# Experts' outputs weighted at eviction and added to two arrays of token sums by accumulating scatters, in place of a combination by gathers

**Profiler page.** One profiled execution on the slowest core, in us unless ns is written; L12 is line 12 of the kernel. 1 busy time (PEld: TensorE's weight loads), 2 busy tenths in 40 slices (PEclk: granted clock), 3 DMA queues, 4 the chain that ended last, 5 costly groups with the idle time before them and its releaser, 6 DMA issues. The chain is left out here.

```text
span 5152.4 us, 74855 instructions
## 1 busy us (share of the span) xinstructions
PE 4323.6 (84%) x25312; PEld 1910.0 (37%) x25312; DVE 3603.6 (70%) x7745; ACT 2676.0 (52%) x5363; POOL 1428.0 (28%) x2104
## 2 busy tenths in 40 slices
PE   4999999999999999999999999999999927999200
PEld 1333333333333333333333333333333216888100
DVE  4887877778787878787878787878786623444344
ACT  0665656565656565656555555555565704555000
POOL 3222323232322223222323232323232220000576
PEclk8999999999999999999999999999999958999655
DMA  4453535353535344444444444444444255555454
GB/s 89 96 87 72 105 70 105 70 105 71 104 78 97 81 94 88 87 98 81 98 82 96 79 97 78 97 79 97 79 102 70 59 147 169 165 165 167 136 149 142
DMA packets 383867, 519.60 MB, mean 101 GB/s; under 512 B 74422, under 2 KB 246072, under 8 KB 383544
## 3 DMA queue, kind: packets, MB, share of 16 engines
q1 hardware_dynamic: 308472, 399.92, 35.4%
q0 software_dynamic: 54272, 102.97, 8.5%
q10 hardware_dynamic: 20800, 12.58, 1.0%
HBM read 308.80 MB, written 187.46 MB: 96 GB/s over the span
## 5 line engine op out<-in xcount | busy, mean ns | idle before, releaser
L619 ACT ACTIVATE prob<-scores 128x512 f32<-128x512 f32 (+3 forms) x4352 | 2146.0, 561 | 1364.1 <-PE scores L434 1354.1
L772 DVE TENSOR_REDUCE pmx<-ring 128x1 f32<-128x512 f32 (+1 forms) x3328 | 1987.9, 663 | 124.5 <-PE ring L512 109.2
L434 PE MATMUL scores<-stacks 98*128 98x512 bf16 (+3 forms) x4352 | 1266.7, 368 | 32.2 <-ACT prob L619 21.9
L456 PE MATMUL outs<-prob,vt 128*32 128x512 f32 x8704 | 1091.2, 574 | 1.8 <-POOL prob L955 1.8
L512 PE MATMUL ring<-stacks 96*128 96x512 bf16 x3072 | 970.5, 388 | 51.8 <-DVE pmx L772 48.4
L434 PEld LDWEIGHTS scores<-stacks 98*128 98x128 bf16 (+1 forms) x4352 | 338.6, 99 | 1209.5 <-ACT prob L619 695.2
L772 DVE TENSOR_REDUCE mc<-ring 128x1 f32<-128x128 f32 (+3 forms) x1024 | 432.5, 482 | 156.8 <-PE ring L529 155.1
L512 PEld LDWEIGHTS ring<-stacks 96*128 96x128 bf16 x3072 | 299.8, 98 | 476.4 <-DVE pmx L772 226.4
L1023 POOL TENSOR_TENSOR split<-rest,split 128x512 bf16<-128x512 f32 (+1 forms) x224 | 218.3, 975 | 886.9 <-DVE split L847 886.6
L844 DVE SCALAR_TENSOR_TENSOR rest<-ring,bcol,split 128x512 f32<-128x512 f32 (+1 forms) x224 | 153.1, 684 | 290.0 <-ACT split L653 288.5
L955 POOL TENSOR_SCALAR_AFFINE_SELECT prob<-prob 128x512 f32<-128x512 f32 x256 | 163.1, 637 | 684.2 <-ACT prob L619 681.7
(11 more groups left out here) (155 smaller groups left out, 4002.6 us busy)
## 6 DMA issues: line engine op xcount, KB each, us to landing
stacks<-scratch_parts SPq DMA_DIRECT2D x768, 128.0 KB, 6.2
stacks<-scratch_parts SPq DMA_DIRECT2D x384, 136.1 KB, 9.8
scratch_parts<-split SPq DMA_DIRECT2D x64, 768.0 KB, 4.8
e_xin<-scratch_slots SPq DMA_DIRECT2D x160, 256.0 KB, 2.8
scratch_outs<-e_yo SPq DMA_DIRECT2D x160, 256.0 KB, 2.2
scratch_parts<-split SPq DMA_DIRECT2D x32, 816.8 KB, 5.0
num<-oc POOLq DMA_DIRECT2D x256, 64.0 KB, 2.5
den<-scratch_inverses POOLq DMA_DIRECT2D x64, 256.0 KB, 6.5
```

The costliest lines, as they stand in the source:

```text
L434: eng.matmul(ps[0:m, k, q0:T], kst[g][0:KR + 2, j, k0:k0 + m], qst[g][0:KR + 2, j, qc + q0:qc + T], start=True, stop=True).then_inc(scored ...
L456: mm = eng.matmul(po[32 * j:32 * j + 32, q0:T], vt[ch][0:m, VW * vi + VE * hl:VW * vi + VE * hl + 32], prob[0:m, n % 2, j, q0:T], start=kt ...
L619: eng.activation(prob[0:m, n % 2, j, q0:T], ps[0:m, i % SB, q0:T], ACT.Exp, scale=SCALE).then_inc(exped.sem, 1)
L772: eng.tensor_reduce(dst, src, AX.X, ALU.max).then_inc(free_of(part, it), 1)
```

**Timings so far.**

| | us |
|---|---|
| median of 3 runs | 5141.52 |
| lowest and highest | 5141.29, 5149.16 |
| the profiled execution's own time | 5154.13 |
| its span in the profile | 5152.4 |
| stage of attention and routing, from the start to | about 4226 |
| expert stage, tables and fills | 4234 to 4282 |
| expert stage, 160 groups | 4282 to about 4797 |
| combination | 4798 to 5152 |

**Computes.**

```python
x = x + tanh(g_xattn) * attention(layernorm(x), ctx)
xf = layernorm(x)                                # 8192 tokens x 256
scores = softmax(xf @ Wg)                        # 32 experts
weights, indices = top_k(scores, 4)
y = zeros_like(xf)
for e in range(32):
    tok = tokens that chose e, at most C = 4 * 32768 / 32 of them
    y = y.at[tok].add(swiglu(xf[tok], W1[e], W2[e], W3[e]) * w[tok, e])
z = swiglu(xf, Ws1, Ws2, Ws3)                    # the shared layer
out = x + tanh(g_ffn) * (y + z)
```

**Patch.** In the first stage a row scattered to `slots` gets 33 more numbers: its token's number and the 32 softmax scores, times the gate of the layer. The row is 289 numbers long, not 256. `rows` and `wts` are not written any more. The residual plus the shared layer goes to the array `sums0`, and `sums1` is filled with zeros.

In the expert stage VectorE copies the token numbers of a group to an integer tile (`name`), ScalarE copies the column of the expert's scores (`wcol`), and the eviction of a group's output is two multiplications by that column in place of one copy. GpSimd adds the 256 rows to `sums0` (even groups) or `sums1` (odd groups) by two indirect DMAs with addition; each pair waits until the pair of two groups before has landed. The empty rows behind the last row of an expert carry numbers of 256 spare rows of the arrays, and the groups behind the last real one read a block of such rows. The third stage becomes a merge: both arrays are loaded, added and stored as the output.

```diff
-        xs = split[0][:, 0:4 * T].bitcast(F32)
+        xs = split[0][:, 0:2 * NQ * ROW].bitcast(F32)
+        xs3 = xs.rearrange("p (q c) -> p q c", c=ROW)
...
+                    full(dve, part, ("shared", NQ - 1))
+                    eng.tensor_scalar(xs3[:, :, C:C + 1], token[:, :].unsqueeze(2), float(T * fin_of(part)), None, ALU.add
+                                      ).then_inc(tagged.sem, 1)
+                    dve.wait_ge(routed, part, 5)
+                    eng.tensor_scalar(xs3[:, :, C + 1:], v3(sm), gates[:, 1:2], None, ALU.mult).then_inc(tagged.sem, 1)
...
-                    step(part, 41, lambda: eng.tensor_scalar(wt, wt, gates[:, 1:2], None, ALU.mult))
-                    step(part, 42, lambda: eng.tensor_tensor(wout[:, :], wt, ok, ALU.mult))
...
-                        xs[:, C * q:C * q + C], None).then_inc(scattered.sem, 16)
+                        xs[:, ROW * q:ROW * q + ROW], None).then_inc(scattered.sem, 16)
...
-                    sp.wait_ge(routed, part, 42)
-                    for dram, tile in ((scr["rows"], rows), (scr["wts"], wout)):
-                        eng.dma_start(dram[bass.ds(fin_of(part), 1)].rearrange("o p c -> (o p) c"), tile[:, :]
-                                      ).then_inc(rows_out.sem, 16)
+                    eng.dma_start(tiles(scr["sums1"], fin_of(part)), zero[:, :].unsqueeze(1).broadcast_to([128, NQ, C])
+                                  ).then_inc(zeroed.sem, 16)
...
+                act_.wait_ge(xin_in[g % U], part, g // U + 1)
+                act_.wait_ge(evicted, part, g - 3)
+                eng.copy(wcol[g % U][:, :].unsqueeze(2), xin[g % U][:, :, bass.ds(e + (C + 1), 1)]).then_inc(weighed.sem, 1)
...
+            def name(part, g):
+
+                u = g % U
+                dve.wait_ge(xin_in[u], part, g // U + 1)
+                dve.wait_ge(added[u % 2], part, g // 2 - 1)
+                eng.tensor_copy(tok[u][:, :].unsqueeze(2), xin[u][:, :, C:C + 1]).then_inc(named.sem, 1)
...
             def evict(part, g):
-                i = g % 2
+                i, u = g % 2, g % U
                 dve.wait_ge(product, part, g + 1)
-                dve.wait_ge(yo_out[i], part, g // 2)
-                eng.tensor_copy(yo[i][:, :, :], py[i][:, :, :]).then_inc(evicted.sem, 1)
+                dve.wait_ge(weighed, part, g + 1)
+                dve.wait_ge(added[i], part, g // 2)
+                for q in range(2):
+                    op = eng.tensor_scalar(yo[i][:, q, :], py[i][:, q, :], wcol[u][:, q:q + 1], None, ALU.mult)
+                    if q:
+                        op.then_inc(evicted.sem, 1)
...
                     silu(part, g)
+                    name(part, g)
                     if g or not part.first:
...
+            eng.iota(zero[:, :, C:], pattern=[[128, 2], [0, 1 + E]], base=tokens, channel_multiplier=1,
+                     allow_small_or_imprecise_dtypes=True).then_inc(consts.sem, 1)
+            pool = Engine(eng, spare["pool"], alone=True)
+
+            def add(part, g):
+                i, u = g % 2, g % U
+                pool.wait_ge(named, part, g + 1)
+                pool.wait_ge(evicted, part, g + 1)
+                pool.wait_ge(added[i], part, g // 2)
+                for q in range(2):
+                    eng.indirect_dma_start(
+                        scr[f"sums{i}"], bass.IndirectOffsetOnAxis(ap=tok[u][:, q:q + 1].bitcast(U32), axis=0),
+                        yo[i][:, q, :], None, compute_op=ALU.add).then_inc(added[i].sem, 16)
+
+            def run(part):
+                for g in range(U):
+                    add(part, g)
+
+            parts(eng, run)
...
             def load(part, g):
                 u = g % U
-                sp.wait_ge(turned, part, g - 3)
+                for ev in (turned, named, weighed):
+                    sp.wait_ge(ev, part, g - 3)
                 if u == 0:
                     _, held["row"] = nc.values_load_multi_w_load_instructions(
-                        table[0:1, bass.ds(U * part.b + g + NT, U)], engines=[mybir.EngineType.SP], min_val=0, max_val=dump - GR)
+                        table[0:1, bass.ds(U * part.b + g + NT, U)], engines=[mybir.EngineType.SP], min_val=0, max_val=spare_rows)
                 eng.dma_start(xin[u][:, :, :], scr["slots"][bass.ds(held["row"][u], GR), :].rearrange("(q p) c -> p q c", p=128)
                               ).then_inc(xin_in[u].sem, 16)
-
-            def store(part, g):
-                i = g % 2
-                sp.wait_ge(evicted, part, g + 1)
-                eng.dma_start(scr["outs"][bass.ds((U * part.b + g) * GR, GR), :].rearrange("(q p) c -> p q c", p=128), yo[i][:, :, :]
-                              ).then_inc(yo_out[i].sem, 16)
...
+def build_merge(nc, B, scr, out):
+
     with ExitStack() as ctx:
-        def sb(name, shape, dt=F32):
...
+        both = [ctx.enter_context(nc.sbuf_tensor(f"m_sums{i}", [128, B, NQ, C], F32)) for i in range(2)]
+        come = [[ctx.enter_context(nc.semaphore(f"m_come{i}_{b}")) for b in range(B)] for i in range(2)]
+        added = ctx.enter_context(nc.semaphore("m_added"))
+        gone = ctx.enter_context(nc.semaphore("m_gone"))
+        rows = lambda dram, b: dram[b * T:(b + 1) * T, :].rearrange("(p q) c -> p q c", q=NQ)
...
+            for b in range(B):
+                for i in range(2):
+                    eng.wait_ge(come[i][b], 16)
+                eng.tensor_tensor(both[0][:, b, :, :], both[0][:, b, :, :], both[1][:, b, :, :], ALU.add).then_inc(added, 1)
+
+        def act_program(eng):
+            for b in range(B):
+                eng.dma_start(both[1][:, b, :, :], rows(scr["sums1"], b)).then_inc(come[1][b], 16)
 
         def sp_program(eng):
...
+            for b in range(B):
+                eng.dma_start(both[0][:, b, :, :], rows(scr["sums0"], b)).then_inc(come[0][b], 16)
+            for b in range(B):
+                eng.wait_ge(added, b + 1)
+                eng.dma_start(rows(out, b), both[0][:, b, :, :]).then_inc(gone, 16)
+            eng.wait_ge(gone, 16 * B)
...
-        "x1z": dram("x1z", [B * T, C]),
+
+        "sums0": dram("sums0", [B * T + 256, C]),
+        "sums1": dram("sums1", [B * T + 256, C]),
...
-        "slots": dram("slots", [dump + 2 * 128 * 16, C]),
-        "outs": dram("outs", [256 * groups, C]),
-        "rows": dram("rows", [B, 128, 16], I32),
-        "wts": dram("wts", [B, 128, 16]),
+        "slots": dram("slots", [dump + 128 * 16 + 256, ROW]),
         "cnt": dram("cnt", [1, E]),
-        "shift": dram("shift", [1, E]),
...
-    build_combine(nc, B, w, scr, out)
+    build_merge(nc, B, scr, out)
```

More of the change, by code:

```diff
@@ L85, in limits @@
     return tokens, cap, stride, groups, dump
+ROW = 256 + 1 + 32
 T, C, TC, CC, H, D = 512, 256, 1601, 128, 16, 16
@@ L97 @@
 RB, SB = 4, 3
-LOADS, CONSTS = 9 + 2 + 4 + 3 + 2, 15
+LOADS, CONSTS = 9 + 2 + 4 + 3 + 2, 17
 KINDS = ("cq", "q", "k", "ck0", "ck1", "ck2", "ck3")
@@ L339, in build_attention @@
         inverse = event("inverse", **each(4))
-        routed = event("routed", M=42, L=42, X=42)
+        routed = event("routed", M=40, L=40, X=40)
+        tagged = event("tagged", M=2, L=2, X=2)
         setup = event("setup", P=3)
@@ L1077, in pool_program @@
                      allow_small_or_imprecise_dtypes=True).then_inc(consts.sem, 1)
+            eng.iota(token[:, :], pattern=[[128, NQ]], base=0, channel_multiplier=1,
+                     allow_small_or_imprecise_dtypes=True).then_inc(consts.sem, 1)
+            eng.memset(zero[:, :], 0.0).then_inc(consts.sem, 1)
             for c in range(4):
-                pool.wait_ge(consts, start, 11 + c)
+                pool.wait_ge(consts, start, 13 + c)
                 eng.memset(kst[c][96:128, :, :], 1.0).then_inc(consts.sem, 1)
@@ L1222, in sp_program @@
             eng.dma_start(scr["cnt"], cnt[0:1, :]).then_inc(cnt_out.sem, 16)
-            for ev, n in ((x1_out, 1), (xn_out, 1), (rows_out, 1), (scattered, 16), (cnt_out, 1), (walled, 20)):
+            for ev, n in ((x1_out, 1), (xn_out, 1), (zeroed, 1), (scattered, 16), (cnt_out, 1), (walled, 20)):
                 sp.wait_ge(ev, left, n)
@@ L1236, in build_experts @@
     tokens, cap, stride, groups, dump = limits(B)
+    spare_rows = dump + T * K
     U = 4
@@ L1243, in build_experts @@
         ident = sb("e_ident", [128, 128])
-        zero = sb("e_zero", [128, 2, C])
-        xin = [sb(f"e_xin{i}", [128, 2, C]) for i in range(U)]
+        zero = sb("e_zero", [128, 2, ROW])
+        xin = [sb(f"e_xin{i}", [128, 2, ROW]) for i in range(U)]
+        tok = [sb(f"e_tok{i}", [128, 2], I32) for i in range(U)]
+        wcol = [sb(f"e_wcol{i}", [128, 2]) for i in range(U)]
         xt = [sb(f"e_xt{i}", [128, KC, GR]) for i in range(2)]
@@ L1293, in build_experts @@
         evicted = event("evicted", **four)
+        named = event("named", **four)
+        weighed = event("weighed", **four)
         xin_in = [event(f"xin_in{u}", 16, F=1, M=1, X=1) for u in range(U)]
```

(115 more changed lines are left out.)

34 lines of the change are left out of this document (17 added, 17 removed).

**Effect.** Change in run time: -2.9%.

The kernel after takes 4997.00 us, median of 8 runs (4987.23 to 5002.09), against 5142.23 before, median of 8 (5139.46 to 5149.16): a ratio of 0.9713, 95% interval 0.9702 to 0.9723, so 145 us less.

A forecast was written before the change was run, and what follows sets the result against it. TensorE was taken to bound the expert stage, with the combination behind it paced by gathers and their waits. 5141.5 - 249 (combination less merge) + 25 (chain) + 15 (draining, longer rows, zeroing) = 4933; predicted 4940 us, range 4870 to 5060.

The forecast's parts named there:

- The expert stage with its draining: Expert stage: about 25 us more over 160 groups, and 5 us for draining the last scatters.
- the 4933 of the sum: Whole kernel: 5141.5 - 249 + 25 + 15 = 4933 us.
- The combination and the merge: After the expert stage: 354 us of combination go, a merge of 105 us comes, taking off 249 us.
- the bound of 81: Merge: moving 25.2 MB at the fills' 310 GB/s takes no less than 81 us.
- GpSimd's issue, the term that failed: Expert stage: GpSimd needs about 2.5 us for two scatters of a group, under 3.19.
- The chain: Expert stage, over two groups: eviction, two issues, handshakes and landing make 6.7 us, 3.35 a group.
- handshakes of 0.3: Expert stage, chain over two groups: handshakes take 0.3 us.
- issues of 2.2: Expert stage, chain over two groups: two scatter issues on GpSimd take 2.2 us.
- a landing of 3.3: Expert stage, chain: a scatter lands in 3.3 us, from a plain gather's 1.8 plus the read of the sums.
- the zeroing: First stage, in attention: zeroing the second array costs 5 us, with DMA engines 0.44 busy.
- The stretch of tables and fills: Fills, tables and start: the longer rows cost about 5 us.

**Why the prediction held, and which of its terms did not.**

**Main cause.** The change gains because the combination, 354 us of gathers and their waits with TensorE idle, is replaced by a landing of the last scatters and a merge of 64 us, together 70, and it gains only 145 us because each accumulating scatter costs GpSimd 1.555 us of issue, with 0.305 to the next, where a plain one costs 0.97. Two of them are 3.72 us a group, above the 3.17 that TensorE needs, and the wait for their landing brings a group to 4.08. With plain writes in place of the additions, all else equal, the kernel took 4860.0 us instead of 4997.0: the additions cost 137 us. With four arrays and four output tiles instead of two, additions kept, it took 4937.0 us and a group 3.70 us, the floor of the issues: so the wait for the landing is worth 60 us. (That kernel leaves half of the sums out of the merge; to read two more arrays would cost about 41 of the 60, an estimate from 16.8 MB at the merge's 411 GB/s.) With four arrays, plain writes in place of the additions gave another 79 us (4857.8): that is the issue, with the landing hidden. With plain writes, two arrays or four took the same (4860.0 and 4857.8), though a group went from 3.33 to 3.24 us; so the wait for the landing costs much only while the dear issue stands in the same chain.

| kernel time, us | additions | plain writes |
|---|---|---|
| two arrays | 4997.0 | 4860.0 |
| four arrays (two left out of the merge) | 4937.0 | 4857.8 |

**The total.** The prediction was 4940 us in a range from 4870 to 5060, and faster with a chance of 0.92; 4997.0 lies inside, 57 us above the middle. The direction and the mechanism were right: the combination off the path, a price in the expert stage through the chain eviction, issue, landing. But the sum was met by terms that missed in both directions, and that is partly luck. The expert stage with its draining cost 122 us more than was put down (152 for 30), which alone makes the 4933 of the sum 5055, at the edge of the range. Two gains brought the time back: 38 us more at the combination, and a first stage that became 49 us shorter where it was to cost 5. These terms are of the two profiled executions, whose distance, 172 us, is 27 more than that of the medians.

**The combination and the merge.** The prediction took off 249 us, from 354 of combination and 105 of merge, with no less than 81 for the merge, a bound from fills of 1 KB rows at 310 GB/s. The profiles show 287 us: from the last eviction to the end 357 before, from the last issue to the end 70 after. From the start of its loads to the end the merge took 64 us, under the bound of 81. Stretch of the merge in the kernel after (busy time of each engine, clock, share of the DMA engines, GB/s):

```profile
4918.00:4978.00 60.00, 0.00 (x0) 0.00 (x0) 19.61 (x16) 0.00 (x0) 0.00 (x0) 0.50 1.02 411
```

411 GB/s, in pieces of 4 KB a partition, with all DMA engines busy as the profile counts (1.02). The bound was no bound because of how its rate was read: the 13.53 us are the stretch in which the 16 fills were issued, and not that in which their bytes moved. In the profile before, the DMA engines moved only 18 GB/s from 4262 to 4267 us, and then the fills ran at 384 GB/s:

```profile
4268.00:4275.00 7.00, 0.00 (x0) 0.00 (x0) 0.00 (x0) 0.00 (x0) 0.00 (x0) 0.50 1.09 384
```

At that rate 25.2 MB take 66 us. What makes 411 of 384 (pieces of 4 KB for 1 KB, two issuing queues for one, reads beside writes) no run took apart. The Trainium skill, DMA: Bandwidth & Descriptors, section Specifications, puts the ceiling of the path to SBUF at 435 GB/s; the 411 of the merge lie below it, so the trace agrees.

**GpSimd's issue, the term that failed.** The prediction said that GpSimd needs about 2.5 us for the two scatters of a group, under the 3.19 of the stage, and put two issues at 2.2 us in the chain. Both were taken from plain indirect transfers (0.95 to 0.97 us each). An addition is dearer: 1.555 us an issue, 3.72 us for two with their gaps. That made GpSimd the new bound of the stage, which the prediction ruled out. With additions of only half of each row the issue stayed at 1.555 us, so it is not the bytes that cost it. The Trainium skill, DMA: Bandwidth & Descriptors, section SWDGE vs HWDGE vs iDMA, says that transfers from GpSimd have their descriptors computed by software, and that addition is possible only there; this fits an issue that grows with the kind of transfer and not with its bytes, but no run here looked at the descriptors.

**The chain.** The prediction's 6.7 us over two groups had an eviction of 0.9, handshakes of 0.3, issues of 2.2 and a landing of 3.3. The trace of the kernel after has 0.88, 0.95 between the eviction's end and the first issue, 3.41 and 2.5, together 7.75; both buffers use the same GpSimd, so one pair often waits for the other, and 8.16 is measured. The landing was over-estimated by 0.8 and the hand-over under-estimated by 0.65; the issue was short by 1.2. The landing was put above that of a plain transfer for the read of the sums, and this doesn't show: behind the end of the second issue the release came after 2.4 us with additions and 2.6 with plain writes (medians of 26 and 65 pairs). An addition costs at its issue and not at its landing. With the plain issue in the measured chain, 0.88 + 0.95 + 2.24 + 2.5 = 6.6 us, or 3.3 a group, close to what the kernel with plain writes showed (3.33). The price of the stage was 152 us and not 30 with the draining.

**The DMA engines** at 0.82 busy look like the bound of the expert stage in the profile after, and are not. With four arrays and tiles they went to 0.87 and each group was faster; with additions of half of each row they fell to 0.65 and the kernel gained 52 us (4944.9), less than the 60 of four arrays with all the bytes.

**The first stage.** The prediction charged it 5 us for the zeroing; in the two profiles it became 49 us shorter. SyncE no longer stands behind the row numbers of a sequence. Put back, this wait made the kernel 16 us slower (5013.4 us), and the matmuls that rank the pairs waited 41.6 us instead of 6.9. That is a part of it; by what path the wait reaches TensorE wasn't traced. The rest stays open. Five profiles of kernels with the new first stage end it between 4172.7 and 4188.3 us, the one with the wait at 4205.5, and that of the kernel before at 4226.4, in an execution 12 us above its median. Of the 49 us, 21 are TensorE's own busy time for the same 22,752 matmuls (3792.9 for 3813.7), at a mean granted clock of 0.97 against 0.96 over the stage.

**Beside the path.** The weighting in two multiplications (0.88 us for one copy of 0.69), the copy of the token numbers, and the 33 more numbers in a row cost little: with plain writes and four arrays, all of these still there, a group took 3.24 us against 3.17. The stretch of tables and fills became 13 us longer; 4 of them are the issues of the last 16 fills (17.5 us for 13.5), whose rows are longer, and the rest wasn't traced.

**What to carry to other kernels.**

Before work is moved into an accumulating scatter, the issue of one such scatter on GpSimd must be known, and not that of a plain one: here 1.86 us with its gap for 128 rows, of 1 KB or of 512 B, and two per group were more than the whole group had taken. Where an output tile is free again only when its scatters have landed, the number of tiles and arrays in turn sets whether the landing is paid for; going from two to four of both hid it and left the issue. Which of the two does it wasn't tested (by the landings it is likely the tile), and each further array has to be read at the end. The rate of a stream is to be read from the bytes moved in a stretch where they flow, and not from the stretch in which its transfers were issued: here 384 GB/s and not 310.

**What the runs showed of the hardware.**

- An accumulating indirect scatter of 128 rows takes GpSimd 1,555 ns, with rows of 1 KB and of 512 B alike; a plain one takes 968 to 980 ns. From the end of the second issue to the release of the waiting VectorE went 2.4 us (median of 26 pairs; 2.53 in the pair shown), in company of loads; with plain writes 2.6 (65 pairs), and with additions of half rows 1.9 (19 pairs).
- Between the end of an eviction on VectorE and the start of the scatter that waited for it lay 0.95 us where GpSimd stood idle for it.
- Loads and stores of 4 KB pieces moved 411 GB/s together on one core; fills of 1 KB rows moved 384 in the kernel before.
- The DMA engines' busy share of 0.82 was no bound: 0.87 and 150 GB/s were reached, from 138, when a wait was taken away.
